# A decoder layer on one core: batch 0 of the experts' input normalised and transposed inside attention, and a new order of logits, positions and shared jobs

### What is the reference?

```python
x = _layernorm(x + _L0_xattn_ref(...), axis=-1)       # attention's norm: "x" below
# experts: E, K, F, FS = (8, 2, 128, 256)
logits = xf @ Wr + expert_bias
top_v, top_i = jax.lax.top_k(logits, K)
probs = jax.nn.softmax(top_v, axis=-1)
rw = jnp.zeros_like(logits).at[jnp.arange(T)[:, None], top_i].set(probs)
h = jax.nn.silu(einsum('td,edf->tef', xf, Wg)) * einsum('td,edf->tef', xf, Wu)
out = einsum('te,ted->td', rw, einsum('tef,efd->ted', h, Wd))
out = out + jax.nn.silu(xf @ Sg) * (xf @ Su) @ Sd     # the shared expert
x = _layernorm(x + out)
```

### Which lines change?

In attention's last turn, after row 7 of batch 0 (`s == 1`) is stored, ScalarE takes the deviations of batch 0, VectorE normalises its 8 rows, and behind the third row's products (`s == FRONT_AT`, which is 2) TensorE transposes them in four groups through the three score banks, each copied by ScalarE to `xT2`. The experts stage normalises and transposes only batch 1, and its order becomes: logits of batch 0, transposes of batch 1, `up(0)`, positions of batch 0, logits of batch 1, `up(1)`, positions of batch 1, `up(2)`, and on as before.

```diff
+    FRONT, FRONT_AT = BB * P // HALF * KD, TURN // NB          # 4, 2
@@ attention, scalar: last turn, behind copy_p and exps
-                if s + AHEAD == TURN:
+                if s == FRONT_AT:
                     warm(nc, mem, ACT.Sqrt, warmed)
+                    act.wait_ge(mean_kept, (TURNS - 1) * TURN + FRONT_AT)
+                    nc.scalar.activation(mem["sd2"][:, 0:BB], mem["mv2"][:, 0:BB, 1], ACT.Sqrt, bias=mem["eps"][:, 0:1]).then_inc(mem["sd2_done"], 1)
+                    for g in range(FRONT):
+                        act.wait_ge(mem["tp2_full"], g + 1)
+                        nc.scalar.activation(mem["xT2"][:, g // KD, g % KD, :], s_ps[g % SG][:], ACT.Copy).then_inc(mem["xT2_copied"], 1)
@@ attention, vector
+            def normalize_front():
+                dve.wait_ge(mem["sd2_done"], 1)
+                nc.vector.reciprocal(mem["rs2"][:, 0:BB], mem["sd2"][:, 0:BB]).then_inc(mem["rs2_done"], 1)
+                dve.wait_ge(mem["rs2_done"], 1)
+                for n in range(BB):
+                    nc.vector.tensor_scalar(mem["x"][:, n, :], mem["x"][:, n, :], mem["mv2"][:, n, 0:1], mem["rs2"][:, n:n + 1],
+                                            ALU.subtract, ALU.mult).then_inc(mem["x_normed"], 1)
             for s in range(TURN):
+                if s == FRONT_AT:
+                    normalize_front()
@@ attention, tensor
+            def transpose_front():
+                for g in range(FRONT):
+                    c, k = divmod(g, KD)
+                    pe.wait_ge(mem["x_normed"], (c + 1) * HALF // P)
+                    pe.wait_ge(clipped, TB * SG + g % SG + 1)
+                    reach(pe, mem["xT2_copied"], g - SG + 1)
+                    for n in range(HALF // P):
+                        last = nc.tensor.transpose(s_ps[g % SG][:, n * P:(n + 1) * P], mem["x"][:, c * HALF // P + n, k * P:(k + 1) * P], mem["ident"][:])
+                    last.then_inc(mem["tp2_full"], 1)
             for s in range(TURN):
                 step(TURNS - 1, s, s + AHEAD < TURN)
+                if s == FRONT_AT:
+                    transpose_front()
@@ experts, scalar
-            for c in range(CH):
+            for c in range(BPB, CH):
                 copy_x(c)
+            silu(0)
+            silu(1)
             for b in range(NB):
                 gate(b)
-            for q in range(2 * BPB + 2):
+            for q in range(2, EARLY):                             # EARLY = 6
                 silu(q)
@@ experts, vector: deviations and normalising for rows BB to TB alone, then
-            for b in range(NB):
-                choose(b)
-            for b in range(NB):
-                place_tokens(b)
+            choose(0)
+            place_tokens(0)
             mix(0)
+            choose(1)
+            mix(1)
+            place_tokens(1)
             for b in range(NB):
                 weigh(b)
-            mix(1)
             mix(2)
@@ experts, tensor
-            for b in range(NB):
-                for c in range(b * BPB, (b + 1) * BPB):
-                    transposes(c)
-                logits(b)
-            positions(0)
-            up(0)
-            positions(1)
-            up(1)
+            logits(0)
+            for c in range(BPB, CH):
+                transposes(c)
+            up(0)
+            pe.wait_ge(xT_copied, CH * KD)
+            positions(0)
+            logits(1)
+            up(1)
+            positions(1)
             up(2)
```

More of the change, by code:

```diff
@@ L1305, in stage_experts @@
     LAG = 4
+    EARLY = 2 * BPB + 2
     PAIRS = TB // 2
@@ L1314, in stage_experts @@
         x = mem["x"]
-        sd, rs = sb("sd2", [P, TB]), sb("rs2", [P, TB])
+        sd, rs = mem["sd2"], mem["rs2"]
         ones = sb("ones", [P, P], BF16)
         before_b = sb("before_b", [P, P], BF16)
-        xT = sb("xT2", [P, CH, KD, HALF])
+        xT = mem["xT2"]
         lg, eq, l2 = (sb(n, [P, BB, E]) for n in ("lg", "eq", "l2"))
@@ L1342, in stage_experts @@
         xsT_ps, gu_ps, hidT_ps, eo_ps = g_ps, u_ps, [bank[0], bank[1]], outs
-        sd_done, rs_done, x_done, cleared = sem("sd2_done"), sem("rs2_done"), sem("x_normed"), sem("cleared")
-        tp_full, xT_copied, logits_done, chosen, pos_done = sem("tp2_full"), sem("xT2_copied"), sem("logits_done"), sem("chosen"), sem("pos_done")
+        sd_done, rs_done, x_done, cleared = mem["sd2_done"], mem["rs2_done"], mem["x_normed"], sem("cleared")
+        tp_full, xT_copied = mem["tp2_full"], mem["xT2_copied"]
+        logits_done, chosen, pos_done = sem("logits_done"), sem("chosen"), sem("pos_done")
         routing, gap_done, th_done, weight_done = sem("routing"), sem("gap_done"), sem("th_done"), sem("weight_done")
@@ L1451, in deviations @@
                 nc.scalar.activation(sd3[:, n0:n1], mv[:, n0:n1, 1], ACT.Sqrt, bias=mem["eps"][:, 0:1]).then_inc(sd3_done, 1)
-            nc.scalar.activation(sd[:], mem["mv2"][:, :, 1], ACT.Sqrt, bias=mem["eps"][:, 0:1]).then_inc(sd_done, 1)
-            for c in range(CH):
+            nc.scalar.activation(sd[:, BB:TB], mem["mv2"][:, BB:TB, 1], ACT.Sqrt, bias=mem["eps"][:, 0:1]).then_inc(sd_done, 1)
+            for c in range(BPB, CH):
                 copy_x(c)
+            silu(0)
+            silu(1)
             for b in range(NB):
                 gate(b)
-            for q in range(2 * BPB + 2):
+            for q in range(2, EARLY):
                 silu(q)
@@ L1465, in _ @@
             deviations(0)
-            for q in range(2 * BPB + 2, 2 * CH):
+            for q in range(EARLY, 2 * CH):
                 silu(q)
@@ L1472, in _ @@
         def _(dve):
[L1473 to L1476, removed]
+            dve.wait_ge(sd_done, NB)
+            nc.vector.reciprocal(rs[:, BB:TB], sd[:, BB:TB]).then_inc(rs_done, 1)
+            dve.wait_ge(rs_done, NB)
+            for n in range(BB, TB):
                 nc.vector.tensor_scalar(x[:, n, :], x[:, n, :], mem["mv2"][:, n, 0:1], rs[:, n:n + 1], ALU.subtract, ALU.mult).then_inc(x_done, 1)
@@ L1628, in _ @@
             add(3)
-            mix(4)
-            mix(5)
+            for q in range(2 * BPB, EARLY):
+                mix(q)
             COMBINE = {XB + 9 + 3 * i: 2 * i for i in range(BB // 2)}
@@ L1647, in _ @@
             normalize(0, 4)
-            mix(6)
+            for q in range(EARLY, 2 * BPB + 3):
+                mix(q)
             normalize(4, 8)
@@ L1700, in up @@
                     pe.wait_ge(mixed_s, q - 1)
-                if q == 2 * BPB + 2:
+                if q == EARLY:
                     pe.wait_ge(xsT_copied, XJ)
@@ L1771, in _ @@
             down(1)
-            up(4)
-            up(5)
+            for q in range(2 * BPB, EARLY):
+                up(q)
             pe.wait_ge(added, PAIRS // 2)
-            pe.wait_ge(mixed_s, 2 * BPB + 2)
+            pe.wait_ge(mixed_s, EARLY)
             pe.wait_ge(table_done, NB)
@@ L1788, in _ @@
                     down_slot(s - 1)
-            up(6)
+            for q in range(EARLY, 2 * BPB + 3):
+                up(q)
             down(2)
@@ L1833, in build @@
         mem["rs1"] = sb("rs1", [P, TB])
+        mem["sd2"], mem["rs2"] = sb("sd2", [P, TB]), sb("rs2", [P, TB])
+        mem["xT2"] = sb("xT2", [P, T // HALF, KD, HALF])
+        for name in ("sd2_done", "rs2_done", "x_normed", "tp2_full", "xT2_copied"):
+            mem[name] = ctx.enter_context(nc.semaphore(name))
         for name, shape in (("w_gu", [P, KD, E, 2 * F]), ("w_sg", [P, KD, 2, F]), ("w_su", [P, KD, 2, F]), ("w_down", [P, FB, D]), ("w_r", [P, KD, E]), ("bias", [P, E]),
```

### Where does the old version spend its time?

One profiled execution on the slowest core, in us unless ns is written; L12 is line 12 of the kernel. 1 busy time (PEld: TensorE's weight loads), 2 busy tenths in 40 slices (PEclk: granted clock), 3 DMA queues, 4 the chain that ended last, 5 costly groups with the idle time before them and its releaser, 6 DMA issues. The chain is left out here.

```text
span 1736.3 us, 33795 instructions
## 1 busy us (share of the span) xinstructions
PE 1600.8 (92%) x11508; PEld 1380.6 (80%) x11508; DVE 1492.3 (86%) x1236; ACT 1375.0 (79%) x2396; POOL 1292.0 (74%) x593
## 2 busy tenths in 40 slices
PE   7977999999899999989999998999999989998995
PEld 3636988888898888889888888988888757776683
DVE  7798999999999999999999999999998555544366
ACT  5887999999899999989999998999996133332241
POOL 0025999999999999999999999999998012221533
PEclk9988999999999999999999999999999999996998
DMA  5714444444544544544444454444445291000563
GB/s 167 132 55 147 152 139 151 140 146 146 176 139 139 152 142 146 165 138 143 146 141 151 138 177 135 142 147 143 142 147 171 83 301 39 0 1 22 173 207 121
DMA packets 197183, 236.14 MB, mean 136 GB/s; under 512 B 81764, under 2 KB 159296, under 8 KB 196817
## 3 DMA queue, kind: packets, MB, share of 16 engines
q1 hardware_dynamic: 185793, 217.86, 40.3%
q0 software_dynamic: 3072, 8.39, 1.6%
q10 hardware_dynamic: 8208, 8.39, 1.4%
HBM read 199.46 MB, written 34.11 MB: 135 GB/s over the span
## 5 line engine op out<-in xcount | busy, mean ns | idle before, releaser
L1052 POOL TENSOR_TENSOR prod<-x,C_all 128x1024 f32<-128x1024 f32 x496 | 1173.8, 2408 | 24.5 <-DVE x L973 23.3
L973 DVE TENSOR_TENSOR_SCAN x<-decay,inp 128x1024 f32<-128x1024 f32 x512 | 1139.7, 2272 | 18.6 <-PE inp L887 8.3
L856 ACT ACTIVATE inT<-duT,B_now 128x256 f32<-128x256 f32 x1536 | 639.9, 496 | 20.8 <-PE inp L887 13.8
L896 PE MATMUL yT<-ident,prod 128*128 128x128 f32 x4096 | 549.4, 277 | 47.6 <-DVE duT L988 6.9
L862 ACT ACTIVATE decay<-delta,rates_now 128x1024 f32<-128x1024 f32 x512 | 557.6, 1137 | 2.7 <-DVE x L973 2.7
L896 PEld LDWEIGHTS yT<-ident,prod 128*128 128x128 f32 x4096 | 448.6, 141 | 106.1 <-POOL prod L1052 96.3
L882 PE MATMUL inp<-ident,inT 128*128 128x128 f32 x3072 | 427.8, 276 | 19.2 <-ACT inT L856 10.0
L882 PEld LDWEIGHTS inp<-ident,inT 128*128 128x128 f32 x3072 | 346.2, 141 | 45.9 <-DVE x L973 24.6
L887 PE MATMUL inp<-B_diag,duT 128*128 128x128 f32 x2048 | 313.4, 276 | 0.1
L887 PEld LDWEIGHTS inp<-B_diag,duT 128*128 128x128 f32 x2048 | 269.9, 192 | 0.5 <-DMA C_all<-C_dram 0.5
L1233 POOL TENSOR_TENSOR p<-p,den 128x1232 f32<-128x1232 f32 x16 | 36.0, 2249 | 118.6 <-DVE den L1197 118.6
(11 more groups left out here) (184 smaller groups left out, 1135.7 us busy)
## 6 DMA issues: line engine op xcount, KB each, us to landing
C_all<-C_dram SPq DMA_DIRECT2D x256, 512.0 KB, 3.8
B_diag<-diag_dram SPq DMA_DIRECT2D x256, 128.0 KB, 3.6
diag_dram<-duT ACTq DMA_DIRECT2D x1, 8192.0 KB, 26.4
xs_dram<-zero SPq DMA_DIRECT2D x2, 2944.0 KB, 18.4
eo_dram<-eo SPq DMA_DIRECT2D x46, 128.0 KB, 2.4
xs<-xs_dram SPq DMA_DIRECT2D x22, 256.0 KB, 3.2
sz_dram<-sz SPq DMA_DIRECT2D x8, 512.0 KB, 2.9
sz_q<-sz_dram SPq DMA_DIRECT2D x4, 1024.0 KB, 7.8
```

The costliest lines, as they stand in the source:

```text
L856: last = nc.scalar.activation(inT[n % N_T][:, c, :], chunks(quarter)[:, c, :], ACT.Identity, scale=B_now[s][:, c, col:col + 1])
L896: last = nc.tensor.matmul(yT[:, c, k * P:(k + 1) * P], prod[i % N_PROD][:, c * P:(c + 1) * P], mem["ident"][:], start=start and c % 2 == 0 ...
L973: nc.vector.tensor_tensor_scan(state[i % N_STATE][:], decay[i % N_DECAY][:], bank(at, i)[:], 0.0, ALU.mult, ALU.add).then_inc(scan_done, 1)
L1052: nc.gpsimd.tensor_tensor(prod[i % N_PROD][:], state[i % N_STATE][:], C_all[n % N_C][:], ALU.mult).then_inc(prod_done, 1)
```

### How long did it take before?

| what | us |
|---|---|
| median of 3 runs | 1739.85 |
| lowest, highest | 1736.12, 1741.89 |
| the profiled execution | 1738.13 |
| its span | 1736.3 |
| TensorE busy in the span | 1600.8 (92%) |
| VectorE, ScalarE, GpSimd busy | 1492.3, 1375.0, 1292.0 |
| last product of attention ends, by the timeline | 1562.63 |
| first instruction of the experts stage | 1564.47 |
| first block of slots transposed | 1624.27 |

### What happened to the run time?

The edit saved 0.57% of the run time.

The changed kernel takes 1726.68 us (median of 5 runs, 1725.75 to 1727.0); the kernel before, run beside it, 1736.12 us (5 runs, 1735.47 to 1741.89). The ratio is 0.9943, 95% interval 0.9926 to 0.9959: 9.4 us faster.

A forecast was written before the change was run, and what follows sets the result against it. TensorE was taken to bound the seam up to the first slot block. About 12 us removed, less attention's last row starting 2.7 us later, gave net 9; allowing partly for another clock fall, 1732 us, range 1725 to 1738.

The forecast's parts named there:

- the net sum of 9: Whole change: about 12 us removed ahead of the first slot block, less the last attention row's 2.7 us later start.
- a case of about 1726: Seam between attention and experts block: if the clock doesn't fall there at all, the kernel takes about 1726 us.
- The sum of about 12 us: Experts block's start to first slot block: wait, transposes, copies and faster logits of both batches together, before attention's added work.
- The wait for normalised rows, batch 0's transposes and its copy leave the experts stage: Ahead of the first slot block: about 2 us of wait, 3.7 of half-clock transposes and 0.7 of copy are removed.
- Batch 1's copy hides under `up(0)`: Experts stage: the copy behind batch 1's transposes is hidden under up(0), another 0.7 us removed.
- Attention's last row starts 2.7 us later: End of attention: 16 transposes (about 1.8 us) and four ScalarE copies of 0.6 delay the last row by 2.7 us.
- The second logits run at full clock behind `up(0)`: Experts stage: logits of batch 1, placed behind up(0), take 3.5 us instead of 7.0.
- The first logits start before the clock falls: Start of the experts block: logits of batch 0 may start before the clock falls, worth 1.3 us.
- TensorE alone bounds the way, and wide products bring the clock back after 3 us: Experts block's start to first slot block: TensorE bounds it, at half clock until wide products have run 3 us.
- The second logits may let the clock fall again and cost `up(1)` 2 to 5 us: Experts stage: batch 1's eight-column logits may lower the clock, costing up(1) 2 to 5 us; then the kernel takes 1736.
- The scatter doesn't take over: First slot block: slots known at 17.6 us plus at most 29.7 give 47.3, beside TensorE's own 47.9.
- The 29.7 us: Experts stage: the most by which the first slot block followed batch 0's known slots, used to check the scatter.

### Why was the prediction right?

The prediction was 1732 us, in a range of 1725 to 1738; measured were 1726.7 us, beside 1736.1 for the kernel before (0.9943, interval 0.9926 to 0.9959). Of the 5.3 us between forecast and measurement 3.7 are the start: it was reckoned from a median of 1739.85 of three runs, and further runs brought the kernel before to 1736.1. The rest is that the net sum of 9 was marked down to 8 for the clock, and 9.4 came. The forecast also had a case of about 1726, if the clock doesn't fall at the seam at all. That the measured time lies there is a coincidence: the clock fell twice.

The main cause of the outcome is that the way of TensorE from the start of the experts block to the first slots became 11.7 us shorter (59.80 to 48.07), while attention grew by 2.1. Before, that way had held 2.1 us of waiting at its start and 27 us at half clock (1565.7 to 1593.0). Two parts did it: the work in attention alone made the kernel 4.6 us faster (1730.97 against 1735.57), the order alone 4.65 (1730.92 against 1735.57), both together 9.4. The medians add up, within intervals of about 2 us for each part; the traces of the parts add up less well, as with the work in attention alone the way was 9.0 us shorter, which is 6.9 with attention's growth taken off, and not 4.6.

The sum of about 12 us came out at 11.7 in part by luck: the first logits gave 1.0 us less than summed, the piece with `up(0)` 1.7 more, and the one with `up(1)` took 0.7 more, and these three cancel.

- *The wait for normalised rows, batch 0's transposes and its copy leave the experts stage (2, 3.7 and 0.7 us).* Right: 2.05 and 4.36 by the timelines. In attention the same 16 transposes took 2.1 us at full clock.
- *Batch 1's copy hides under `up(0)` (0.7 us).* Right: 0.89 for transposes and copy together.
- *Attention's last row starts 2.7 us later, behind the four copies on ScalarE.* Right in kind, and an estimate that the quoted rows don't show; the last row ends 7.95 us behind the third instead of 5.9, so 2.1.
- *The second logits run at full clock behind `up(0)`: 3.5 instead of 7.0.* Right in this trace: 3.69 instead of 6.84 from start to start. But the place behind `up(0)` is not the only way to it: with the work in attention alone, and the second logits ahead of `up(0)`, they took 4.15, as the clock was back just before them.
- *The first logits start before the clock falls, 1.3 us.* Mis-sized: 0.34, as the clock fell 0.4 us into the block.
- *TensorE alone bounds the way, and wide products bring the clock back after 3 us.* Incomplete. In the kernel before the clock came back 3.7 us into `up(0)`; in the changed kernel 0.6 us into it, right behind 16 transposes, and the piece with `up(0)` and one `positions` takes 3.98 instead of 5.67, 1.7 us that the sum lacked. Beside it, VectorE had held the way before: `up(2)` waited for `mix(0)`, VectorE's part of the first shared job, which came behind choosing and placing the tokens of both batches. By the trace that set the 10.3 us from the second logits' end to `up(2)`, and 10.3 again in the kernel before with both pauses filled, though the clock was back 4.6 us behind the logits' end there and 4.0 before. The change moves `mix(0)` ahead of the second choice, and the two `up` pieces together take 9.31 instead of 10.32. How much of this the clock would have given without the new order on VectorE was not run.
- *The second logits may let the clock fall again and cost `up(1)` 2 to 5 us.* It happened (at 1582.4, with TensorE busy throughout), and cost less: `up(1)` took 5.09 us from its start to that of `positions`, where the same takes 3.4 to 3.6 at full clock, so about 1.6.
- *The scatter doesn't take over.* Right: the loads behind it began at 1604.3, and TensorE came to the first slots at 1610.6. The slots were known 16.3 us after the block's start, where 17.6 was expected. The 29.7 us given as the most between known slots and first slot block was no such bound: it held TensorE's own work too, and was 31.8 after. With the order alone the slots were known 7.6 us earlier in the block and the kernel gained 4.65, so the slots' time is not what was gained.

What lowers the clock was asked of four kernels. Filling the pause at the seam with wide products didn't keep it: in the changed kernel it fell 3 us later, inside the logits, with a pause of 0.3 us (1727.5 us, as without the filling), and in the kernel before it fell inside the logits too (1735.1, no difference). Widening the logits' products from 8 to 128 columns alone didn't keep it at the seam either: it fell 0.9 us into them, behind the pause of 1.9 us, but was back 3.4 us later, and the fall in the second logits vanished (1722.9). With both the clock stayed full and the kernel took 1720.5. So there are two causes, and each lets the clock fall without the other: the pause of 1.9 us, and the 8-column products, which the records show as TensorE busy. The Trainium skill, in "TensorE: Matmul & The Clock Gate", What's actually happening, says that the clock goes by how busy TensorE has lately been. The trace agrees for the pause; for the 8-column products the records' busy share, 1.00 at the fall of 1582.4, doesn't show it.

Open: in which share of all runs the single falls occur. Each kernel has one trace. With both pauses of the kernel before filled the trace is about 3 us shorter at the seam, and the medians don't differ. The kernel before itself took over 1739 us in 4 of 19 runs and 1733.6 to 1737.4 in the others, and no run here shows what sets these four apart.

### What carries over to other kernels?

Judge a stretch of TensorE by the granted clock beside the busy share: at the seam before, the logits' 32 products of 8 columns (64 records) ran for 13.7 us at half clock with TensorE busy, and the transposes beside them at half clock too. If such products can't be avoided, put them behind wide ones, as the change did with half of them, or widen them up to the time of their own weight load, where the further columns cost nothing (3.8 us for 32 records either way at full clock, of which the weight loads are busy 3.65 to 3.76), and keep pauses away from them. Behind wide ones is only a partial cure: in the changed kernel the clock fell 0.4 us before the second logits' end. Look also for the engine that waits beside TensorE: a full clock is worth nothing in a piece whose end another engine sets, as VectorE did ahead of `up(2)`. To value a moved piece, divide the stretch at the starts of the same pieces in both timelines; here eight differences sum to the whole. Then run each part alone: the medians of the two parts added up here, while the single pieces did not stay the same from kernel to kernel.

### What did the runs show of the hardware that was not expected?

- In these runs products of 128 columns brought the clock back, and products of 8 didn't. Wide logits behind a fall at 1564.0 had it back at 1567.5; 8-column logits of 6.9 us had not. The clock also came back behind transposes: with the work in attention alone it was back at 1576.1, behind 16 transposes of 128 columns and no wide product since 1563.8, and in the changed kernel and with the order alone it was back 0.6 and 0.3 us behind the same 16, with `up(0)` just begun. The Trainium skill, in "TensorE: Matmul & The Clock Gate", Part 4: PE-mode transpose, says that the full clock doesn't engage for transposes; here the measurement differs, and it decides: 16 of them took 1.91 us at a granted clock of 1.00 in the kernel before with its pauses filled, and 3.65 at 0.50. Not every such group brought it back: in the kernel before two groups of 16 went by at half clock.
- Ahead of the first slot block, where TensorE reads the number of its expert into a register, stands a pause of 2.3 to 2.6 us in all eight traces. The profile names nothing that ends it, and that it is the read was not tested. In the changed kernel the clock fell behind it for 3.4 us and the first four slot blocks took 6.1 us instead of 5.1; in the kernel before, and with wide logits, it didn't.
